# Two residual transfers in place of sixteen, and another order of the transfers behind the last block

### What does this kernel compute?

```python
# x: (16, 32, 128, 128) f32
def _L0_conv_ref(x, wq, bq, wk, bk, wv, bv, wb, bb):
    d = 16.0
    q = _conv2d(x, wq, bq, 1)
    k = _conv2d(x, wk, bk, 1)
    v = _conv2d(x, wv, bv, 1)
    bias = _conv2d(x, wb, bb, 3)
    attn = jnp.einsum('bchw,bcjw->bchj', q, k) / d + bias
    a = jax.nn.softmax(attn, axis=1)
    return jnp.einsum('bchw,bcjw->bchj', v, a)

def _L1_conv_ref(x, weights1, weights2):
    x_ft = jnp.fft.rfft2(x)
    lo = jnp.einsum('bixy,ioxy->boxy', x_ft[:, :, :m1, :m2], weights1)   # m1 = m2 = 16
    hi = jnp.einsum('bixy,ioxy->boxy', x_ft[:, :, -m1:, :m2], weights2)
    out_ft = zeros; out_ft[:, :, :m1, :m2] = lo; out_ft[:, :, -m1:, :m2] = hi
    return jnp.fft.irfft2(out_ft, s=(H, W))

x = x + _L0_conv_ref(_gn(x), wq, bq, wk, bk, wv, bv, wb, bb)    # _gn: group norm, 16 groups
x = x + _L1_conv_ref(_gn(x), weights1, weights2)
```

### Which lines change?

`load_res` moves the residual's input in two transfers of 16 channels over all 128 partitions, 1 MB each, where it had sixteen of four channels over every second partition, 128 KB each; the semaphores shrink from eight to two, so `residual` waits for a whole half. Behind the last block the second half's load, the constants of the transform back, one saved image and the store of the modes of image 14 (`store_xf(B - 2)`) with the wait for its landing come ahead of the first weights; the first half's load and the saved modes come behind two parts of the weights; `load_fin(2, 2)` comes last.

```diff
+        res_half = [xr[:, :, :].rearrange("p a b -> p (a b)"), dt[:, :, :].rearrange("p a b -> p (a b)")]
...
-        s_xr = [sem(f"s_xr{k}") for k in range(NF)]
+        s_xr = [sem(f"s_xr{k}") for k in range(2)]
...
             def load_res(n, k):
 
-                if k == 0:
+                if k == 1:
+                    sp.wait_ge(s_lo1, min(NPH * (n + 2), NPH * B))
+                else:
                     sp.wait_ge(s_rc, n + 1)
-                if k == 4:
-                    sp.wait_ge(s_lo1, min(NPH * (n + 2), NPH * B) if isinstance(n, int) else NPH * (n + 2))
-                c0 = CB * k
-                for h in range(2):
-                    frm = x[n, c0:c0 + CB, h::2, :].rearrange("c h w -> h c w") if isinstance(n, int) else \
-                        x[bass.ds(n, 1), c0:c0 + CB, h::2, :].rearrange("a c h w -> h (a c) w")
-                    sp.dma_start(res[k][h:P:2, :].rearrange("p (c w) -> p c w", c=CB), frm).then_inc(s_xr[k], 16)
+                frm = x[n, CB * 4 * k:CB * 4 * (k + 1)].rearrange("c h w -> h c w")
+                sp.dma_start(res_half[k].rearrange("p (c w) -> p c w", w=W), frm).then_inc(s_xr[k], 16)
...
-                            for k in range(NF):
+                            for k in range(2):
                                 load_res(b - 1, k)
...
-            for k in range(NF):
-                load_res(B - 1, k)
-
...
+            for u in range(NPH):
+                sp.wait_ge(s_fill[u], 16 * NBLK * B)
+            load_res(B - 1, 1)
+            sp.dma_start(gw_s, gw).then_inc(s_late, 16)
+            sp.dma_start(gh_s, gh).then_inc(s_late, 16)
+            sp.wait_ge(s_x1_st, 64 * (B - 1))
+            load_fin(1, 1)
+            store_xf(B - 2)
+            sp.wait_ge(s_xf_st, 1 + 16 * CB * (B - 1))
             sp.wait_ge(s_score_mm, NF * B)
             load_weights(0)
             load_weights(1)
-            for u in range(NPH):
-                sp.wait_ge(s_fill[u], 16 * NBLK * B)
-            sp.dma_start(gw_s, gw).then_inc(s_late, 16)
-            sp.dma_start(gh_s, gh).then_inc(s_late, 16)
+            load_res(B - 1, 0)
+            load_modes(0, B - 1)
             sp.wait_ge(s_v2, B)
             load_weights(2)
             sp.wait_ge(s_score_ev, NF * B)
             load_weights(3)
-            store_xf(B - 2)
-            sp.wait_ge(s_xf_st, 1 + 16 * CB * (B - 1))
-            load_modes(0, B - 1)
-            sp.wait_ge(s_x1_st, 64 * (B - 1))
-            load_fin(1, 1)
             load_fin(3, 3)
-            sp.wait_ge(s_out_mm, NF * B)
-            load_fin(2, 2)
             store_xf(B - 1)
             sp.wait_ge(s_xf_st, 1 + 16 * CB * B)
             load_modes(B - 1, B)
+            sp.wait_ge(s_out_mm, NF * B)
+            load_fin(2, 2)
...
             def residual(n):
                 for f in range(NF):
-                    dve.wait_ge(s_xr[f], 32 * (n + 1))
+                    dve.wait_ge(s_xr[f // 4], 16 * (n + 1))
                     dve.wait_ge(s_out_mm, NF * n + f + 1)
```

### Where does the old version spend its time?

One profiled execution on the slowest core, in us unless ns is written; L12 is line 12 of the kernel. 1 busy time (PEld: TensorE's weight loads), 2 busy tenths in 40 slices (PEclk: granted clock), 3 DMA queues, 4 the chain that ended last, 5 costly groups with the idle time before them and its releaser, 6 DMA issues.

```text
span 2477.1 us, 104273 instructions
## 1 busy us (share of the span) xinstructions
PE 2196.8 (89%) x48272; PEld 2092.2 (84%) x48272; DVE 1719.8 (69%) x2918; ACT 956.4 (39%) x1409; POOL 95.7 (4%) x133
## 2 busy tenths in 40 slices
PE   1998999999999999899999999999999999615997
PEld 1998999899998989898999999999999999515553
DVE  6468686868686877777687868686877783615544
ACT  1444444344343534343444444444343443100542
POOL 0000000000000000000000000000000000000000
PEclk6999999999999999999999999999999999758888
DMA  2647565656656574748484756665656556396699
GB/s 74 251 184 261 201 230 212 228 196 230 230 202 231 186 264 177 266 169 289 162 277 165 267 197 232 225 235 213 228 214 228 214 197 228 79 235 189 206 350 308
DMA packets 264203, 540.78 MB, mean 218 GB/s; under 512 B 50592, under 2 KB 184416, under 8 KB 259296
## 3 DMA queue, kind: packets, MB, share of 16 engines
q1 hardware_dynamic: 263776, 534.21, 62.4%
HBM read 118.90 MB, written 69.21 MB: 76 GB/s over the span
## 4 chain that ended last, share of the span: by engine, by line
PE 77%; DVE 8%; DMA 6%; SPq 4%; issue 4%; ACT 1%; DVEq 0%; POOL 0%; ACTq 0%
PE ps L1228 35%; PE ps L1194 19%; PE ps L1267 5%; PE ps L1243 5%; PE ps L1256 5%; PE ps L1390 4%; DVE st L755 3%; DMA xr<-in_x 3%; PE ps L1278 2%; PE ps L1382 1%; SPq L333 1%; SPq L285 1%; DMA dd<-src 1%; DVE sc L902 1%; SPq L444 1%
## 5 line engine op out<-in xcount | busy, mean ns | idle before, releaser
L1228 PE MATMUL ps<-wbo_s,dd 128*128 128x96 f16 (+2 forms) x5120 | 578.4, 198 | 24.5 <-issue 24.5
L1194 PE MATMUL ps<-wqg_h,dd 128*128 128x96 f16 x4096 | 547.4, 206 | 47.4 <-DMA dd<-src 33.5
L1228 PE MATMUL ps<-wbo_l,dd 128*128 128x96 f16 (+2 forms) x5120 | 578.2, 198 | 10.8 <-issue 10.6
L1228 PE MATMUL ps<-wbo_h,dd 128*128 128x96 f16 (+2 forms) x5120 | 578.4, 198 | 0.0
L1194 PE MATMUL ps<-wqg_s,dd 128*128 128x96 f16 x4096 | 548.0, 207 | 7.2 <-issue 7.2
L1194 PE MATMUL ps<-wqg_l,dd 128*128 128x96 f16 x4096 | 547.6, 206 | 0.0
L1228 PEld LDWEIGHTS ps<-wbo_s,dd 128*128 128x128 f16 x5120 | 474.2, 98 | 27.7 <-issue 27.6
L1228 PEld LDWEIGHTS ps<-wbo_l,dd 128*128 128x128 f16 x5120 | 471.7, 98 | 12.6 <-issue 12.6
L1228 PEld LDWEIGHTS ps<-wbo_h,dd 128*128 128x128 f16 x5120 | 478.0, 98 | 0.0
L1194 PEld LDWEIGHTS ps<-wqg_h,dd 128*128 128x128 f16 x4096 | 408.7, 100 | 47.8 <-issue 47.8
L1228 PE MATMUL ps<-wbe_l,dd 128*128 128x64 f16 (+1 forms) x5120 | 437.7, 186 | 1.4 <-issue 0.9
(11 more groups left out here) (140 smaller groups left out, 3501.1 us busy)
## 6 DMA issues: line engine op xcount, KB each, us to landing
dd<-src SPq DMA_DIRECT2D x512, 660.0 KB, 4.5
x_scratch<-sc SPq DMA_DIRECT2D x60, 512.0 KB, 6.1
xin<-in_x SPq DMA_DIRECT2D x32, 608.0 KB, 7.4
xin<-in_x SPq DMA_DIRECT2D x32, 560.0 KB, 7.0
xr<-in_x SPq DMA_DIRECT2D x128, 128.0 KB, 6.1
dt<-in_x SPq DMA_DIRECT2D x128, 128.0 KB, 2.9
qkvb<-x_scratch SPq DMA_DIRECT2D x8, 2048.0 KB, 10.3
out<-qkvb SPq DMA_DIRECT2D x16, 1024.0 KB, 10.6
```

The costliest lines, as they stand in the source:

```text
L1194: last = mm(ps[:, 2 * k + j, i * T3:(i + 1) * T3], dd[:, at + t:at + t + W], wqg[part][:, ph, :], start=(ph == 1 and i + part == 0), stop= ...
L1228: last = mm(dst, dd[:, at + t:at + t + W], mov, start=start, stop=True, skip_group_check=True)
```

### How fast was the old version?

| | before |
|---|---|
| time, median of 3 runs | 2482.22 us (2475.25 to 2487.33) |
| profiled execution, its own time | 2479.11 us |
| profiled execution, span | 2477.1 us |
| TensorE busy | 2196.8 us, 89% of the span |
| VectorE busy | 1719.8 us, 69% |
| ScalarE busy | 956.4 us, 39% |
| chain of waits: TensorE, VectorE, DMA, SyncE queue | 77%, 8%, 6%, 4% |
| granted TensorE clock, mean of the span | 0.949 |
| last block ends, last stage (transform back) begins | about 2116 us, about 2297 us |

### Did it help?

Change in run time: +0.75%.

| | before | after |
|---|---|---|
| time, median | 2480.20 us (2471.48 to 2487.33, 10 runs) | 2498.91 us (2491.05 to 2505.93, 10 runs) |
| span of the profiled execution | 2477.1 us | 2492.9 us |
| end of the last block | 2116.34 us | 2164.78 us |
| last modes issued, from the end of the last block | 2227.61 us, 111.3 us | 2242.65 us, 77.9 us |
| from there to the end | 249.5 us | 250.3 us |

The kernel became slower: the ratio is 1.0075, with a 95% interval of 1.0058 to 1.0091. The table says how: the part with the sixteen iterations grew by 48.4 us, the part behind the last block up to the last modes shrank by 33.4 us, and the rest by nothing worth naming (+0.8). 48.4 - 33.4 + 0.8 = 15.8 us, the difference of the two spans.

What follows compares the result with a forecast made beforehand. It took TensorE to bound the steady iterations and the SyncE queue to set the end behind the last block. The terms summed to 2482 - 25 (new order) + 12 (halves) = 2469 us, range 2445 to 2494.

Steps and rivals of the forecast that it cites:

- both places: VectorE's residual waits in the iterations, 10.8 us over ten; image 14's mode store behind the last block, 27.71 us of issue.
- The price of the halves: In the iterations, waiting for 1 MB instead of 256 KB delays channel group 0 by 0.8 us in each of 15: +12 us.
- That discount: In the iterations, 2.3 us without overlap was priced at 0.8 us: small transfers already shared engines, one issue replaces eight.
- The sum of the prediction: Whole kernel: 2482 - 25 + 12 = 2469 us, from the gain behind the last block and the iterations' delay.
- Its unfavourable case: In the iterations, first halves land 2.3 us late or more, TensorE stalls, its clock falls: 42 us, 2499 us; slower had 0.18.
- 25 us for the new order: Behind the last block, the last modes are loaded about 25 us before 2227.61.
- the forecast one: Behind the last block, image 14's mode store lands near 2129, then transfers bound; the last residual, 7 us later, stays hidden.
- The last weights landed 65 us after the end of the last block: Behind the last block, old modes land near 2129, transfers take 52 us, so the last weight part lands near 2181.
- its old 8.9 us: Behind the last block, the last store's earlier cost, 2227.61 - 2218.76; scaling near 2193, the store near 2202.

### Why was the prediction wrong?

The main cause: with the residual's input (`x`, loaded again) moved in halves, the first step of the residual addition waits for 1 MB instead of 256 KB. From the first issue to that step it took 11.8 us (median of 14 iterations), where it had taken 9.5 us in the nine iterations in which VectorE waited for it. VectorE's waits for the residual rose from 10.8 us (10 times) to 52.0 us (15 times), and TensorE, which may not fill a PSUM bank again before VectorE has read it, stood for them. The halves alone, without any reordering, made the kernel 55 us slower (2531.7 against 2476.57 us), and coarse waiting alone, on the old sixteen transfers, 59 us slower than fine waiting in the same order (2506.43 against 2447.29 us).

- *What acts on the path.* The prediction named both places, VectorE's wait for the residual in the iterations and the store of the old modes (those of image 14) behind the last block. Both held: each part, run alone, moved the time, by +55 and by -35 us.
- *The price of the halves, and the step that failed.* The prediction put 0.75 MB more at 331 GB/s, 2.3 us, and then cut it to 0.8 us in each of 15 iterations, because the small transfers "already shared the engines" and one issue replaces eight. That discount was wrong. The first step came 2.3 us later, the whole undiscounted term, and the queue spent 0.4 us more on setting the shape of the large transfer. The wait fell on 14 iterations and not 15, and each became 3.4 us longer (48.1 / 14), of which TensorE was idle for 2.5 and busy for 1.0: 48 us instead of 12.
- *Why there was nothing to discount.* With the second half held back until the first had landed, the first still took 11.0 to 12.3 us to land, so what comes behind it hardly matters. What stands ahead of it does: four image loads of about 0.6 MB each are issued in the 7 us before the residual, and in one iteration of the kernel before three of them were still under way when it was issued. In the fifteenth iteration, which has no such loads, the half landed after 7.3 us instead of 11.8, and VectorE did not wait. This fits what the Trainium skill's page "DMA: Bandwidth & Descriptors", section "Queues, rings and completion order", states: on each DMA engine descriptors are consumed in ring order. The trace agrees: the median landing was 11.4 us with nothing of the residual behind the first half and 11.8 us with the second half right behind it. That the first small pair was not slowed by its successors either is inferred from this; no run removed them.
- *What the delay does to TensorE.* TensorE waited 29.1 us longer for the residual, and over 14 iterations it was also busy 13.7 us longer with the same matmuls. In the attention step of one iteration it stood 5.09 us instead of 2.04, then the granted clock was half (1.2 of 2.4 GHz) for part of the 48 matmuls that follow; its mean over them was 0.67 where it had been 0.77, and they took 8.72 us instead of 7.57. The sum of the prediction had no term for this. Its unfavourable case had the full 2.3 us, the stall and the falling clock, and with 2.8 us an iteration came to 2499 us; the median is 2498.9. That case had the mechanism right, but the close match is partly luck: the halves cost 48 us where it had 42, and the new order gave 33 to 35 us where it had 25.
- *The end.* The prediction gave 25 us for the new order; the last modes were loaded 33.4 us sooner after the last block, and the new order alone gave 35.4 us. The mechanism was the forecast one: the store of the old modes, ready at 2119.7 us and issued at 2164.04 us before, now goes out at once; then the transfer of the weights bounds, and the last residual, whose first step comes 4.2 us later after the end of the last block than before (5.4 us of waiting), is hidden. The last weights landed 65 us after the end of the last block, as forecast, but by two misses that cancelled: the first weights went out 4 us sooner, since the store of the old modes took 3.3 us and not 8.9, and the transfers took 56 us instead of 52. Most of the missed 8 us is the last store: it was priced at its old 8.9 us, from issue to the load of what it stored, and took 3.3 us (2239.32 to 2242.65). In the old order 6 MB of saved images stood ahead of it and the DMA engines were 77% busy in its 8.9 us; in the new one they had been only 11% busy in the 7 us before it, while the second statistics were computed.
- *The sum.* -33 + 12 would still have been a faster kernel; -33 + 48 is a slower one. The size of one term decided the sign.
- *Open.* One transfer of 256 KB over all partitions brought the first step about 0.3 us later than two of 128 KB (9.7 against 9.4 us, from the first issue), and the time 5 us higher (2452.49 against 2447.29), within the scatter of the runs; whether that is the packets' form or the spread over the DMA engines was not tried.

### What carries over to other kernels?

A transfer is worth its own semaphore at the size at which its consumer starts. Where the chain of waits shows the landing of the first piece before the consumer's first step, merging pieces adds the time of the added bytes to every such iteration. The Trainium skill's page "DMA: Bandwidth & Descriptors", section "Rules for kernel authors", says to coalesce many small transfers into a large one, and puts the overhead at sizes under 64 KB. The pieces here had 128 KB, and the merged form lost 55 us, since in the iterations the chain of waits ran through the first of the sixteen issues and not through the others. A small store that later work waits for goes ahead of bulk loads in the queue, and it pays to look at what lies ahead of it in the queue, not only at its own bytes. A term of the form "bytes over rate" should not be discounted by an overlap that no row shows, and a stall of TensorE can cost more than its length, by the slower matmuls behind it.

### What did the runs show of the hardware?

The second 1 MB transfer, issued right behind the first, held the SyncE queue for about 7 us, while the first took 0.7 us of issue:

```profile
349.07 0.72 SPq L316 DMA_DIRECT2D xr<-in_x  x1
350.25 7.10 SPq L316 DMA_DIRECT2D dt<-in_x  x1
```

Held back until the first had landed, it took 0.7 us too, and right behind the first but with no image loads ahead of the two, 2.2 us. So the two large issues took 7.8 us of the queue where the sixteen small ones took 13.3 (7.34 + 5.93 us in the same iteration), and not two times 0.7: the saving from fewer issues was less than half. Why the second one is held was not tried.
